# A two-layer gated cross-attention block: attention in groups of two batches instead of four, rows kept on chip, tile work spread over the steps; down product of the experts in two parts, weights staged in two buffers

## The chip, the core and the metric

The kernel runs on one core of a Trainium2 chip. TensorE (PE) multiplies into eight PSUM banks; VectorE (DVE), ScalarE (ACT) and GpSimd (POOL) do the elementwise work; SyncE (SP) issues nearly all DMAs. The engines run their own instruction streams in order and wait for each other by semaphores. The metric is device time in microseconds, median of the timed runs.

## What is computed

Two layers on x of (32, 100, 512), with a context of (32, 361, 512). Layer 0 adds a summary of the context and a mixture of 16 experts (top 2, capacity 256); layer 1 is attention over the context's 361 rows and the batch's own 100 rows, and a feed-forward layer whose operands are rounded in blocks of 32. Cut to what the change touches:

```python
# layer 0, experts: buf (16, 256, 512) holds the tokens sent to each expert
g = silu(einsum('ech,ehi->eci', buf, w_gate)); u = einsum('ech,ehi->eci', buf, w_up)
expert_out = einsum('eci,eih->ech', g * u, w_down)      # i = 352
x2 = x1 + topk_w[0] * expert_out[slot 0] + topk_w[1] * expert_out[slot 1] + ...
# layer 1, attention of one batch, all 512 wide, one head; n = layernorm(x2)
q = n @ wq; k = concat(ctx, n @ wk); v = concat(ctx, n @ wv)
x3 = x2 + tanh(g) * (softmax(q @ k.T / sqrt(512)) @ v) @ wo
# layer 1, feed-forward: weights rounded once per block of 32
gate, up = mx_dequant(gate_w), mx_dequant(up_w)         # (2048, 512) each
```

## The kernel before

The stages run one after the other, each a block with a barrier: summary, routing with the shared expert, experts (`expert_phase`), attention (`attention_phase`), feed-forward (`mx_phase`). Products of near-float32 precision are made of three bf16 products (`PAIRS`): each operand is split into a high part, copied by ScalarE, and a low part, the rest, subtracted by VectorE or POOL. Hence the pairs `_hi` and `_lo` everywhere: ScalarE copies a PSUM bank to the high half, VectorE subtracts it for the low half, and only then may TensorE use the tile and the bank again.

**Experts.** `part(t, k)` runs for 16 experts. Weights of gate and up arrive in float32 in one buffer `gu_raw` and are split into `gu[k]` (two buffers): `split` on ScalarE (L1100) and on VectorE (L1194). TensorE does gate-up (three pieces m, L1279), transposes of the next slots, of a tile of `down2` and of a strip of wq, wk, wv, wo (L1254, L1262), and the down product (L1298), which waits for all three pieces of `hT`. SP reloads `gu_raw` for t+1 as soon as both splits of t are done. VectorE also rounds the `down2` tile (`mx_piece`).

**Attention.** Written out in full in Python for 32 batches. A *step* is one batch b; a *group* is NB = 4 batches, whose rows share one projection to q and k (`project`: eight products of 128 x 400, L1856, alternating over banks 4 and 5). TensorE's step is attend(b-1), score(b), turn_tile, output(b-1), turn_prob(b), turn_rows(b+4), new_values(b+1), and after the group's last batch project(t+1). For each batch the rows of the stage before are loaded into `xin` (two buffers), POOL gathers the two experts' rows into `fetched` by indirect DMA, VectorE adds them (`gathered`, L1675) and takes `moments`, POOL makes the reciprocal root (`norm`), VectorE normalizes. The sum x2 is sent to DRAM (`send_x2`) and read back into `xres` for the residual `add` (L1772).

Beside that, attention rounds and transposes 32 tiles of 128 x 512 of gate_w and up_w for the last stage, four in each group: VectorE's `tile_blocks` (L93 to L97), `tile_divided` (L1704), `tile_step` (L1710, L1713), `tile_rounded` (L1717); POOL's `scale_tile` (L1557, L1560); TensorE's `turn_tile` (L1933), one in each step; ScalarE's `tile_hi` and VectorE's `tile_lo` (L1722). VectorE does three tiles of a group between the eight pieces of `project_lo` (`beside`), the fourth in the first two steps. POOL's `values` (L1539) makes the low half of the context rows.

## Time and profile before

| | |
|---|---|
| median of three timed runs | 2226.33 us (2224.66 to 2232.59) |
| profiled execution, its own time | 2248.14 us |
| its span, first to last instruction | 2246.0 us |
| busy: PE, DVE, ACT, POOL | 1926.8, 1467.6, 574.6, 814.1 us |
| mean granted clock of TensorE | 0.936 of 2.4 GHz |
| attention, from 823.8 us to about 1428 us of the span | 27% of the span |

"Busy" is the time in which an engine executes at least one instruction. A row of the waits says who waited, for whom, how long in total, how often, and the longest. In a timeline, the figure in brackets is the idle time of the engine just ahead of the row and what ended it; "issue" means that no releaser is shown. A row with xN merges N instructions.

### The profile page before, as it was taken

What the parts mean: (1) busy time and instruction counts of PE and PEld (TensorE: products, weight loads), DVE (VectorE), ACT (ScalarE), POOL (GpSimd) and SP (SyncE); (2) the same over time, 40 slices, a digit from 0 to 9 for tenths busy, and PEclk for the clock granted to TensorE, in tenths of its full rate; (3) what the DMA queues carried; (4) which work ended last, traced back from release to release, by engine and by line L of the source; (5) the groups of instructions that cost most, each with busy time, mean ns of one, the idle gap of its engine ahead of it and who ended that gap; (6) DMA issues with size and microseconds to landing.
All of it is one profiled execution on the core that took longest, in us unless ns stands there. A gap on an engine that the chain in (4) does not pass through costs nothing. (4 is left out here: it accounts for less than half of the span.)

```text
span 2246.0 us, 34744 instructions
## 1 busy us (share of the span) xinstructions
PE 1926.8 (86%) x12227; PEld 1110.2 (49%) x12303; DVE 1467.6 (65%) x2539; ACT 574.6 (26%) x1085; POOL 814.1 (36%) x665
## 2 busy tenths in 40 slices
PE   3527988989788855798988999599999999999998
PEld 1214555455566733565655667344444444444443
DVE  1076577652578855677876776377777777777774
ACT  0121231221466632232323323111111111111110
POOL 0154424430232333564644544033333333333332
PEclk8757999999899987999999999799999999999999
DMA  9572412211788853987979885233333233332322
GB/s 308 185 251 96 141 52 103 88 49 35 246 259 269 273 168 105 216 145 160 196 159 199 142 177 137 84 85 71 70 65 75 61 70 70 70 65 61 70 63 50
DMA packets 367985, 291.31 MB, mean 130 GB/s; under 512 B 250054, under 2 KB 278726, under 8 KB 367632
## 3 DMA queue, kind: packets, MB, share of 16 engines
q1 hardware_dynamic: 357744, 268.51, 47.3%
q0 software_dynamic: 10144, 21.53, 3.8%
q8 instruction: 59, 0.97, 0.2%
q14 instruction: 38, 0.31, 0.1%
HBM read 170.87 MB, written 66.90 MB: 106 GB/s over the span
## 5 line engine op out<-in xcount | busy, mean ns | idle before, releaser
L2211 PE MATMUL bank<-gateT,xqT 128*128 128x512 bf16 x1150 | 268.7, 383 | 25.9 <-DMA xqT<-mxb 21.0
L2211 PE MATMUL bank<-upT,xqT 128*128 128x512 bf16 x1200 | 275.7, 379 | 0.0
L2225 PE MATMUL bank<-downT,mhT 128*128 128x512 bf16 x1200 | 269.6, 382 | 6.6 <-DMA mhT<-hb 6.6
L2092 POOL TENSOR_TENSOR hq<-hr,hscale 128x1024 f32<-128x1024 f32 x50 | 95.6, 1912 | 292.8 <-DVE hr L2173 292.8
L2211 PEld LDWEIGHTS bank<-gateT,xqT 128*128 128x128 bf16 x1200 | 118.1, 99 | 167.9 <-DMA xqT<-mxb 21.1
L2225 PEld LDWEIGHTS bank<-downT,mhT 128*128 128x128 bf16 x1200 | 118.0, 98 | 150.4 <-DMA mhT<-hb 7.1
L2211 PEld LDWEIGHTS bank<-upT,xqT 128*128 128x128 bf16 x1200 | 117.6, 98 | 142.1 <-issue 1.0
L1856 PE MATMUL bank<-xgT,wT 128*128 128x400 bf16 x768 | 148.5, 359 | 35.3 <-DVE qT L1748 34.0
L2163 DVE TENSOR_TENSOR hraw<-mact,bank 128x512 f32<-128x512 f32 x100 | 68.3, 683 | 129.8 <-ACT mact L2126 129.8
L2126 ACT ACTIVATE mact<-bank 128x512 f32<-128x512 f32 x100 | 59.2, 592 | 325.5 <-PE bank L2211 325.5
L1279 PE MATMUL bank<-xsT,gu 128*128 128x256 bf16 (+1 forms) x1152 | 130.1, 275 | 0.9 <-DVE xsT L1203 0.8
L1856 PEld LDWEIGHTS bank<-xgT,wT 128*128 128x128 bf16 x768 | 79.5, 104 | 103.5 <-DVE qT L1748 36.8
L2095 POOL TENSOR_TENSOR hb<-hq,hb 128x1024 bf16<-128x1024 f32 x50 | 106.5, 2130 | 64.8 <-ACT hb L2122 64.8
L1279 PEld LDWEIGHTS bank<-xsT,gu 128*128 128x128 bf16 (+1 forms) x1152 | 116.8, 107 | 16.7 <-issue 6.3
L878 PE MATMUL bank<-xT,gs 128*128 128x384 bf16 (+3 forms) x720 | 116.2, 314 | 9.9 <-DVE hs L706 8.9
L1539 POOL TENSOR_TENSOR V<-arow,V 128x512 bf16<-128x512 f32 (+1 forms) x96 | 115.8, 1232 | 5.3 <-ACT V L1615 5.3
L878 PE MATMUL bank<-xT,us 128*128 128x384 bf16 (+3 forms) x720 | 111.0, 305 | 0.0
L1913 PE MATMUL bank<-wT,oT 128*100 128x512 bf16 x384 | 91.6, 390 | 22.4 <-issue 21.2
L894 PE MATMUL bank<-ds_,hsT 128*128 128x512 bf16 (+1 forms) x440 | 103.2, 385 | 1.5 <-issue 0.6
L2122 ACT ACTIVATE hb<-hq 128x1024 bf16<-128x1024 f32 x50 | 52.8, 1055 | 180.7 <-POOL hq L2092 180.7
L878 PEld LDWEIGHTS bank<-xT,gs 128*128 128x128 bf16 (+1 forms) x720 | 71.9, 103 | 49.3 <-issue 17.5
L636 ACT ACTIVATE sg<-bank 128x384 f32<-128x384 f32 (+3 forms) x60 | 26.1, 436 | 269.4 <-PE bank L878 269.4
(254 smaller groups left out, 3501.3 us busy)
## 6 DMA issues: line engine op xcount, KB each, us to landing
crow<-in_ctx SPq DMA_DIRECT2D x32, 512.0 KB
arow<-in_ctx SPq DMA_DIRECT2D x32, 512.0 KB
gu_raw<-in_L_ffn_w_gate SPq DMA_DIRECT2D x16, 704.0 KB
gu_raw<-in_L_ffn_w_up SPq DMA_DIRECT2D x16, 704.0 KB
slots_d<-zeros SPq DMA_DIRECT2D x4, 2048.0 KB
xs<-slots_d SPq DMA_DIRECT2D x16, 512.0 KB
down_raw<-in_L_ffn_w_down SPq DMA_DIRECT2D x16, 512.0 KB
eout_d<-eo SPq DMA_DIRECT2D x32, 256.0 KB, 2.1
```

What stands on the lines that cost most here:

```text
L878: ins = pe.matmul(bank[2 * (q % 2) + v][0:rows_, 0:tn * P].rearrange("r (t q) -> r t q", q=P), w_[:, w, c, i0:i0 + rows_], xT[:, t0:t0 + t ...
L894: ins = pe.matmul(bank[4 + j % 3][:, :], hT[0:rows_, a, c, j * P:(j + 1) * P], ds_[0:rows_, w, c, :], start=n == 0, stop=n == 17)
L1279: ins = pe.matmul(bank[(k + m) % 2][0:rows, u * CAP:(u + 1) * CAP], gu[k][:, w, u, c, i0:i0 + rows], xsT[k][:, a, c, :], start=n == 0, sto ...
L1539: pool.tensor_tensor(v[0:rows, r, LO, :], rows_of[0:rows, r, :], v[0:rows, r, HI, :], ALU.subtract).then_inc(v_lo, 1)
L1856: ins = pe.matmul(bank[4 + q % 2][:, 0:NB * S], wT[:, h, c, w, (q % DC) * P:(q % DC + 1) * P], xgT[u][:, a, c, :], start=n == 0, stop=n == 11)
L1913: ins = pe.matmul(bank[3][0:S, :], oT[:, a, c, :], wT[:, h, c, WO, :], start=n == 0, stop=n == 11)
L2092: pool.tensor_tensor(blocks(hq[j][:, :]), blocks(hr[:, :]), wide(hscale[:, :], MXB), ALU.mult).then_inc(hdq_done, 1)
L2095: pool.tensor_tensor(hb[j][:, LO, :], hq[j][:, :], hb[j][:, HI, :], ALU.subtract).then_inc(hq_lo, 1)
L2126: act.activation(act_g[v][:, :], bank[v][:, :], ACT.Silu).then_inc(silu_done, 1)
L2163: dve.tensor_tensor(hraw[:, v * D:(v + 1) * D], act_g[v][:, :], bank[2 + v][:, :], ALU.mult).then_inc(h_done, 1)
L2211: ins = pe.matmul(bank[2 * u + v][:, :], xqT[k][:, a, c, :], w[:, h, c, i0:i0 + D], start=n == 0, stop=n == 11)
L2225: ins = pe.matmul(bank[6 + k][:, :].rearrange("p (r q) -> p r q", r=4), hT[j][:, a, c, :], downT[:, h, 2 * j + c // 4:16:4, c % 4, :], sta ...
```

## The change

In the experts, `gu_raw` becomes two buffers, the load of t+2 is issued where that of t+1 was, and the down product is made in two parts: the first two pieces of `hT` for both halves of the slots, then the third.

In attention NB is 2: sixteen projections of 128 x 200 columns over four banks instead of eight of 128 x 400 over two. The rows live in a ring of eight buffers `xrow`: loaded, summed, normalized, and used for the residual in place; x2 no longer goes to DRAM. `fetched` has two buffers from the start, and no other tile lends space. Tile n belongs to step n on every engine (three source buffers, two for the rounded tile), and `beside` is gone. `project_lo` stands ahead of the gathered adds instead of behind them. `tile_divided(b+1)` stands at the head of VectorE's step, `tile_step(b+1)` ahead of `pT`'s low half, `tile_rounded(b+1)` and `tile_blocks(b+2)` at the step's end.

```diff
-        gu_in, down_in = [sem(f"gu_in{n}") for n in range(2)], sem("down_in")
+        gu_in, down_in = [[sem(f"gu_in{k}{n}") for n in range(2)] for k in range(2)], sem("down_in")
...
-                def load_w(t):
+                def load_w(t, k):
                     for n, w in enumerate((w_gate, w_up)):
-                        sp.dma_start(gu_raw[:, n, :, :],
+                        sp.dma_start(gu_raw[k][:, n, :, :],
                                      w[bass.ds(t, 1), :, :].rearrange("a (c p) i -> p (a c) i", p=P)
-                                     ).then_inc(gu_in[n], 16)
+                                     ).then_inc(gu_in[k][n], 16)
...
-                load_w(0)
+                load_w(0, 0)
...
+                load_w(1, 1)
                 sp.wait_ge(xs_ps, 2)
                 load_xs(1)
 
                 def part(t, k):
-                    if not last_of(t, E):
+                    if not isinstance(t, int) or t < E - 2:
 
                         sp.wait_ge(gu_hi, 2 * t + 2)
                         sp.wait_ge(gu_lo, 2 * t + 2)
-                        load_w(t + 1)
+                        load_w(t + 2, k)
+                    if not last_of(t, E):
                         sp.wait_ge(dn_hi, t + 1)
                         sp.wait_ge(dn_lo, t + 1)
...
-                    pe.wait_ge(hT_hi, 3 * t + 3)
-                    pe.wait_ge(hT_lo, 3 * t + 3)
                     pe.wait_ge(dn_lo, t + 1)
-                    for s in range(2):
-                        if later(t, 1):
-                            pe.wait_ge(eo_done, 2 * t + s - 1)
-                        n = 0
-                        for c, (_, rows) in enumerate(IC):
-                            for a, w in PAIRS:
-                                ins = pe.matmul(bank[4 + s][:, :], hT[0:rows, a, c, s * P:(s + 1) * P],
-                                                dn[0:rows, w, c, :], start=n == 0, stop=n == 8)
-                                n += 1
-                        ins.then_inc(out_ps, 1)
+                    for c0, c1 in ((0, 2), (2, 3)):
+                        pe.wait_ge(hT_hi, 3 * t + c1)
+                        pe.wait_ge(hT_lo, 3 * t + c1)
+                        for s in range(2):
+                            if later(t, 1) and c0 == 0:
+                                pe.wait_ge(eo_done, 2 * t + s - 1)
+                            for c in range(c0, c1):
+                                rows = IC[c][1]
+                                for n, (a, w) in enumerate(PAIRS):
+                                    ins = pe.matmul(bank[4 + s][:, :], hT[0:rows, a, c, s * P:(s + 1) * P],
+                                                    dn[0:rows, w, c, :], start=c == 0 and n == 0,
+                                                    stop=c == 2 and n == 2)
+                            if c1 == 3:
+                                ins.then_inc(out_ps, 1)
                 repeat(pe, Steps(pe, None), E, part, unroll=2, tail=2)
                 mx_turn(E - 1)
...
-    NB = 4
+    NB = 2
...
+    RING = 8
...
-        pick = [sb(f"apick{n}", [S, 4], U32) for n in range(NB)]
-        lead_x = [crow[1][0:S, n, :] for n in range(2)]
...
+        xrow = [sb(f"xrow{k}", [S, D]) for k in range(RING)]
...
-        xres = [sb(f"xres{k}", [S, D]) for k in range(2)]
         xn = sb("axn", [S, D])
...
+        def row_of(n):
+            return xrow[n % RING][:, :]
...
+                def load_x(n):
+                    if n >= RING:
+                        sp.wait_ge(x3_out[n % 2], 16 * ((n - RING) // 2 + 1))
                         apart(sp)
...
+                    sp.dma_start(row_of(n), xs_d[n * S:n * S + S, :]).then_inc(x_in[n % RING], 16)
...
+                for b in range(B):
+                    if b + 6 < B:
+                        load_pick(b + 6)
+                    if b + 5 < B:
+                        load_x(b + 5)
+                    if b + 3 < B:
+                        load_tile(b + 3)
+                    if b == 0:
+                        turn_keys(1)
+                        load_ctx(3)
+                    if b + 2 < B:
+                        turn_keys(b + 2)
+                    if b + 4 < B:
+                        load_ctx(b + 4)
+                    if b >= 1:
+                        send(b - 1)
+                send(B - 1)
                 for k in range(2):
...
-                        if inside(b + AHEAD, B):
-                            norm(b + AHEAD, 1 - k)
-                        if i == 1:
...
-                            scale_tile(t, 3)
-                        if i == 3 and not last_of(t, GR):
-                            for n in range(3):
-                                scale_tile(t + 1, n)
...
+                for b in range(B):
+                    if b >= 1:
+                        scale_tile(b)
+                    if b == 0:
+                        values(1)
+                    if b + 2 < B:
+                        values(b + 2)
+                    if b + AHEAD + 1 < B:
+                        fetch(b + AHEAD + 1)
+                    if b + AHEAD < B:
+                        norm(b + AHEAD)
 
             @block.scalar
...
-                            project_lo(t + 1)
-                repeat(dve, st, GR, part, unroll=2, head=GR)
...
+                    if b >= 1:
+                        attended_lo(b - 1)
+                    if b + 1 < B:
+                        tile_divided(b + 1)
+                    dve.wait_ge(s_ps, b + 1)
...
+                        norm(b + NB)
+                    inverse(b)
+                    if b + 1 < B:
+                        tile_step(b + 1)
+                    dve.wait_ge(pT_hi, b + 1)
+                    dve.tensor_tensor(pT[:, LO, 0:2, :].rearrange("p c s -> p (c s)"), bank[7][:, 0:2 * S],
+                                      pT[:, HI, 0:2, :].rearrange("p c s -> p (c s)"), ALU.subtract)
...
+                    if b + NB < B:
+                        rows_lo(b + NB)
+                    tile_lo(b)
+                    if b >= 1:
+                        add(b - 1)
+                    if i == NB - 1 and t + 1 < GR:
+                        project_lo(t + 1)
+                    if b + AHEAD < B:
+                        gathered(b + AHEAD)
+                        moments(b + AHEAD)
+                    if b + 1 < B:
+                        tile_rounded(b + 1)
+                    if b + 2 < B:
+                        tile_blocks(b + 2)
                 attended_lo(B - 1)
...
-                def project(t, u):
+                def project(t):
+                    u = t % 2
                     pe.wait_ge(xg_hi, t * NB + NB)
                     pe.wait_ge(xg_lo, t * NB + NB)
+                    if t >= 1:
+                        pe.wait_ge(w_lo, t * NB)
                     for q in range(8):
-                        if q >= 2 or later(t, 1):
-                            pe.wait_ge(qk_lo, t * 8 + q - 1)
-                        if q < 2 and later(t, 1):
-                            pe.wait_ge(w_lo, t * TILES - 1 + q)
+                        if q >= 4:
+                            pe.wait_ge(qk_lo, t * 8 + q - 3)
+                        if q == 3 and t >= 1:
...
                             for a, h in PAIRS:
-                                ins = pe.matmul(bank[4 + q % 2][:, 0:NB * S],
+                                ins = pe.matmul(bank[4 + q % 4][:, 0:NB * S],
...
+                for b in range(B):
+                    t, i = b // NB, b % NB
+                    if b >= 1:
+                        attend(b - 1)
+                    if i == 0:
+                        pe.wait_ge(qk_lo, t * 8 + 8)
+                    score(b)
+                    turn_tile(b)
+                    if b >= 1:
+                        output(b - 1)
+                    turn_prob(b)
+                    if b + NB < B:
+                        turn_rows(b + NB)
+                    if i == 0:
+                        new_values(b + 1)
+                    elif b + 1 < B:
+                        new_values(b + 1)
+                        project(t + 1)
```

VectorE, one step of attention: before, the second step of a group, whose head still belongs to the fourth tile (`awq` is the rounded tile, `awsrc` its source, `anmax` the row maximum that ScalarE's exponential needs, `amv` the moments).

```order
L93 TENSOR_REDUCE awamax<-awsrc 128x16
L95 TENSOR_SCALAR awscale<-awamax 128x16
L97 RECIPROCAL awinv<-awscale 128x16
L1704 TENSOR_TENSOR awq<-awsrc,awinv 128x512
L1759 TENSOR_TENSOR oT<-bank,oT 128x400
L1797 TENSOR_REDUCE anmax<-bank 100x1
L1800 TENSOR_SCALAR anmax<-anmax 100x1
L1754 TENSOR_TENSOR Vn<-bank,Vn 100x512
L1690 TENSOR_SCALAR axn<-xin,amv,arstd 100x512
L1764 RECIPROCAL arinv<-aesum 100x1
L1766 TENSOR_SCALAR grinv<-arinv,gains 100x1
L1807 TENSOR_TENSOR pT<-bank,pT 128x200
```

After, the corresponding place, the same in every step:

```order
L93 TENSOR_REDUCE awamax<-awsrc 128x16
L95 TENSOR_SCALAR awscale<-awamax 128x16
L97 RECIPROCAL awinv<-awscale 128x16
L1678 TENSOR_TENSOR oT<-bank,oT 128x400
L1641 TENSOR_TENSOR awq<-awsrc,awinv 128x512
L1719 TENSOR_REDUCE anmax<-bank 100x1
L1722 TENSOR_SCALAR anmax<-anmax 100x1
L1673 TENSOR_TENSOR Vn<-bank,Vn 100x512
L1622 TENSOR_SCALAR axn<-xrow,amv,arstd 100x512
L1684 RECIPROCAL arinv<-aesum 100x1
L1686 TENSOR_SCALAR grinv<-arinv,gains 100x1
L1647 TENSOR_SCALAR awsrc<-awq 128x512
```

The scales of the next tile still stand at the end of the step before; the division moved behind `oT` and is now between `oT` and the maximum in each step, and the two operations of `tile_step` (the first of them is the last row) come ahead of `pT`.

VectorE, the end of a group, where the projection's low halves are made. Before:

```order
L1772 SCALAR_TENSOR_TENSOR xres<-bank,grinv,xres 100x512
L1675 SCALAR_TENSOR_TENSOR xin<-fetched,apick,xin 100x512 x2
L1681 BN_STATS astats<-xin 100x6
L1683 BN_AGGR amv<-astats 100x2
L1748 TENSOR_TENSOR qT<-bank,qT 128x400
L93 TENSOR_REDUCE awamax<-awsrc 128x16
L95 TENSOR_SCALAR awscale<-awamax 128x16
L97 RECIPROCAL awinv<-awscale 128x16
L1748 TENSOR_TENSOR qT<-bank,qT 128x400
L1704 TENSOR_TENSOR awq<-awsrc,awinv 128x512
```

After:

```order
L1660 TENSOR_TENSOR upT<-bank,upT 128x4x128
L1692 SCALAR_TENSOR_TENSOR xrow<-bank,grinv,xrow 100x512
L1668 TENSOR_TENSOR qT<-bank,qT 128x200 x4
L1668 TENSOR_TENSOR nkT<-bank,nkT 128x200 x4
L1605 SCALAR_TENSOR_TENSOR xrow<-fetched,apick,xrow 100x512 x2
L1612 BN_STATS astats<-xrow 100x6
L1614 BN_AGGR amv<-astats 100x2
L1655 TENSOR_TENSOR awq<-awq,awsrc 128x512
L93 TENSOR_REDUCE awamax<-awsrc 128x16
L95 TENSOR_SCALAR awscale<-awamax 128x16
```

The eight subtractions moved ahead of the gathered adds and have no tile work between them; the rounding of one tile stands behind the adds and moments.

TensorE, one expert, from the gate-up product to the down product. Before:

```order
L1279 MATMUL bank0<-xsT1,gu1 128x256 x24
L1279 MATMUL bank1<-xsT1,gu1 96x256 x24
L1245 MATMUL bank2<-identb,xs 128x128 x8
L1245 MATMUL bank3<-identb,xs 128x128 x8
L1254 MATMUL bank6<-ident,edq 128x128 x4
L1262 MATMUL bank7<-ident,esquare 128x128 x4
L1298 MATMUL bank4<-dn,hT 128x512 x9
L1298 MATMUL bank5<-dn,hT 128x512 x9
```

After:

```order
L1280 MATMUL bank0<-xsT1,gu1 128x256 x24
L1280 MATMUL bank1<-xsT1,gu1 96x256 x24
L1246 MATMUL bank2<-identb,xs 128x128 x8
L1246 MATMUL bank3<-identb,xs 128x128 x8
L1255 MATMUL bank6<-ident,edq 128x128 x4
L1263 MATMUL bank7<-ident,esquare 128x128 x4
L1300 MATMUL bank4<-dn,hT 128x512 x6
L1300 MATMUL bank5<-dn,hT 128x512 x6
L1300 MATMUL bank4<-dn,hT 128x512 x3
L1300 MATMUL bank5<-dn,hT 128x512 x3
```

The 18 products of the down stage are the same ones; their third piece moved to the end, with a wait of its own.

## Rows read from the trace of the kernel before

**Rows 1.** Windows: busy us (count) of each engine, granted clock, DMA share, GB/s.
```profile
865.10:891.50 26.40, 23.16 (x108) 12.19 (x109) 16.21 (x32) 5.85 (x12) 5.42 (x6) 0.84 0.32 101
891.50:1382.30 490.80, 435.84 (x3686) 302.49 (x3684) 356.36 (x693) 161.21 (x364) 251.83 (x249) 0.96 0.88 171
```

**Rows 2.** Timeline of one expert: start, duration, engine, line, operation, [idle before].
```profile
713.50 8.03 PE L1279 MATMUL bank<-xsT,gu 128*128 128x256 bf16 x72
...
716.98 0.42 DVE L1216 TENSOR_TENSOR h<-act_g,bank 128x256 f32<-128x256 f32 x1 [2.52 <-ACT act_g L1139]
...
724.50 3.84 PE L1298 MATMUL bank<-dn,hT 128*128 128x512 bf16 x17 [1.20 <-ACT hT L1144]
724.60 3.40 DVE L1194 TENSOR_TENSOR gu<-gu_raw,gu 128x1408 bf16<-128x1408 f32 x2
...
728.24 3.99 PE L1279 MATMUL bank<-xsT,gu 128*128 128x256 bf16 x35
```

**Rows 3.** Timeline of TensorE: gate-up of experts 1 and 15, first and last of 15.
```profile
592.93 8.02 PE L1279 MATMUL bank<-xsT,gu 128*128 128x256 bf16 x72
...
803.48 8.02 PE L1279 MATMUL bank<-xsT,gu 128*128 128x256 bf16 x72
```

**Rows 4.** Waits of ScalarE, 576 to 822 us: total, times, longest.
```profile
ACT gu L1100 <- DMA gu_raw<-in_L_ffn_w_gate: 8.7, 12, 1.3
```

**Rows 5.** Waits, 890 to 1420 us, in attention.
```profile
DVE xres L1772 <- issue: 34.7, 12, 7.9
...
PE bank L1856 <- DVE qT L1748: 30.8, 6, 8.5
...
DVE xin L1675 <- DMA xin<-xs_d: 19.9, 13, 3.6
```

**Rows 6.** Timeline of TensorE: the one projection without a stall.
```profile
1363.95 16.40 PE L1856 MATMUL bank<-xgT,wT 128*128 128x400 bf16 x96
```

**Rows 7.** Timeline of one step of attention, from one attend to the next.
```profile
1037.08 0.56 PE L1886 MATMUL bank<-pT,V 128*128 128x100 bf16 x9
...
1038.70 0.42 DVE L1710 TENSOR_SCALAR awsrc<-awq 128x512 uint32<-128x512 uint32 x1
...
1039.62 0.69 DVE L1717 TENSOR_TENSOR awq<-awq,awsrc 128x512 f32<-128x512 f32 x1
...
1040.39 1.26 POOL L1557 TENSOR_TENSOR awq<-awq,awsrc 128x512 f32<-128x512 f32 x1 [2.76 <-DVE awq L1717]
...
1041.62 0.62 PE L1933 MATMUL bank<-ident,awq 128*128 128x128 f32 x4
1041.80 1.05 POOL L1560 TENSOR_TENSOR awq<-awq,awscale 128x512 f32<-128x512 f32 x1
...
1044.67 0.52 PE L1924 MATMUL bank<-ident,prob 100*128 100x100 f32 x4
...
1045.83 0.37 DVE L1807 TENSOR_TENSOR pT<-bank,pT 128x200 bf16<-128x200 f32 x1 [1.26 <-ACT pT L1655]
...
1047.96 0.56 PE L1886 MATMUL bank<-pT,V 128*128 128x100 bf16 x9
...
1048.12 1.53 DVE L1675 SCALAR_TENSOR_TENSOR xin<-fetched,apick,xin 100x512 f32<-100x512 f32 x2
...
1050.58 0.65 DVE L93 TENSOR_REDUCE awamax<-awsrc 128x16 f32<-128x512 f32 x1
...
1051.14 0.57 POOL L396 TENSOR_TENSOR arstd<-arstd,apower 100x1 f32<-100x1 f32 x1
...
1051.76 2.75 DVE L1704 TENSOR_TENSOR awq<-awsrc,awinv 128x512 f32<-128x512 f32 x1
```

**Rows 8.** Timeline of VectorE: its first work in attention.
```profile
837.91 1.54 DVE L1675 SCALAR_TENSOR_TENSOR xin<-fetched,apick,xin 100x512 f32<-100x512 f32 x2 [17.12 <-DMA fetched<-eout_d,apick]
```

**Rows 9.** The page's part 6: issues by POOL, median us to landing.
```profile
fetched<-eout_d,apick POOLq DMA_INDIRECT x60, 7.3
```

**Rows 10.** Window from the maximum's scale to the inverse, same step.
```profile
1042.50:1044.56 2.06, 2.06 (x11) 1.23 (x10) 2.02 (x5) 0.74 (x2) 2.06 (x3) 1.00 0.00 0
```

526 lines of the change are left out of this document (195 added, 331 removed).

## Prediction

> **What bounds the kernel now.** I read the windows of the stages first, then the timeline of one expert, then the waits and the timeline of attention. The profiled execution took 2248.1 us, 1.0% above the 2226.3 us median of the three timed runs; the sum below is a difference against its span, and I apply it to the median. The edits lie in the expert stage and in attention. In the long middle of attention, from the first score (batch 0) to that of batch 28, TensorE is busy 436 of 490.8 us and VectorE 356 [rows 1]: TensorE sets the time, and about 55 us of it are stalls.
>
> An expert's cycle is a loop through VectorE. Gate-up starts at 713.50; the first `h` follows at 716.98; VectorE then works through to the end of the two weight splits at 724.60 + 3.40 = 728.00; the next gate-up starts at 728.24 [rows 2]. The down product, which waited 1.20 us, ended together with the splits. That is 14.74 us, while the 14 cycles from 592.93 to 803.48 average 15.04 [rows 3]. ScalarE waited 8.7 us in 12 pieces for gate weights [rows 4]; that is the likely cause of the longer cycles.
>
> In attention the third product of a projection waited 30.8 us in 6 pieces for `qT`: its PSUM bank is freed late because VectorE comes late. VectorE itself waited 34.7 us before the residual add (no releaser is shown; the add also needs the reload of `xres`) and 19.9 us for `xin` [rows 5]. Without stalls a projection costs TensorE 16.2 us (the row of 16.40 less its last latency [rows 6]) and a batch 10.9 (1037.08 to 1047.96 [rows 7]): 59.8 for four batches. They average 490.8 / 7 = 70.1.
>
> **Experts.** SP issues the load for t+2 where it issued that for t+1, behind the same waits, so no transfer comes later and weights are there a cycle early. ScalarE's waits go and the cycle falls to 14.74, less about 0.1 because the down product's earlier end brings POOL's work forward: 14 x (15.04 - 14.65) = 5.5 us. The split down product removes TensorE's 1.20 us, but the next gate-up still waits for the splits at 728.00, so within the loop that buys nothing. After the last expert only output follows: 12 of the 18 products (3.84 / 18 = 0.21 each) move ahead of the wait, -2.5. With 0.5 for the first cycle: **-8.5**. Bounds: -4 (the longer cycles have another cause and only the end gains) and -13 (the VectorE loop shrinks by as much again).
>
> **Start of attention.** Project(0) needed four batches' rows and began at 865.1 [rows 1]; now it needs two. VectorE's first gathered add was at 837.91 [rows 8]; I keep that. POOL now has `scale_tile(0)`, `values(0)` (three operations of about 1.15, between the 1.05 and 1.26 of [rows 7]) and `norm(0)` (estimated 1.7) ahead of fetch(2), so it issues from about 843. A gather lands 7.3 us after its issue [rows 9], the second at about 852. Add and moments take 2.46 (1048.12 to 1050.58 [rows 7]); norm, transpose, copy and subtraction another 3. Project(0) starts near 857.5, 7.7 earlier. From there to the first score it took 26.4 us at a granted clock of 0.84 [rows 1]; now with half the columns (8.2 us at the full 2.4 GHz, 16.4 at 1.2 GHz, from [rows 6]) and no tile work on VectorE between: 13, new_values included. **-21**, bounds -16 and -24.
>
> **Tail behind batch 28.** Sixteen projections of 200 columns replace eight of 400, and one of the sixteen falls here: +8.2, with 3.8 for the steps that still have tile and row work: **+12**, bounds +9 and +14.
>
> **Middle: fourteen pairs of batches.** TensorE's columns stay the same: 8.2 us per projection. Twice the weight loads I cost at nothing, hidden under the products: nine 100-column products with their loads lasted 0.56 us (row 1047.96 [rows 7]), at most 0.062 each, and one of 200 columns needs 16.2 / 192 = 0.084. Two row transfers per batch disappear with SP's waits for them, and `project_lo` now stands ahead of the gathered adds. I take the stalls of [rows 5] as gone.
>
> What is late next is the tile. Before, three tiles of four were rounded on VectorE during the projection and scaled on POOL well ahead. Now `tile_rounded(b+1)` ends VectorE's step b, POOL's `scale_tile(b+1)` follows, and TensorE's `turn_tile(b+1)` stands ahead of `output(b)` and of the transpose of the probabilities. Let R be the end of tile_rounded. From [rows 7]: that transpose at 1044.67 to `pT` at 1045.83 is 1.16; to the gathered add at 1048.12, 2.29; adds and moments 2.46; rounding 0.69 (row 1039.62): 6.6. POOL first ends the norm's power at 1051.71, which is R + 0.44; its two tile operations (1040.39 to 1042.85) and 0.1 bring the tile to R + 3.0; tile to transpose is 3.05 (1041.62 to 1044.67). A step without projection is 6.6 + 6.05 = **12.65**, against 10.9 before. With one: 6.05, then 3.29 to the projection (1044.67 to 1047.96), 8.15, last copies 0.7, 2.46, 0.69: **21.3**. A pair is 33.95.
>
> VectorE adds to this. Between R and the maximum that releases ScalarE's exponential it now has the next tile's scales, `oT` and `tile_divided`, and POOL is always in scale_tile and values at that moment. The tile_divided of 1051.76, which met values, took 2.75 us where it is an operation of the size of the 0.69 one [rows 7]; it sat through two POOL operations. Arriving at R + 2.5, with POOL's second tile operation ending at R + 2.9 and values behind it, the same loss ends it at R + 4.6, and the exponential at R + 6.2. Maximum's scale, Vn, norm and inverse then take 2.0 [rows 10] (0.5 more beside POOL) and tile_step 0.9 (0.42 twice, row 1038.70): VectorE takes up `pT` at R + 8.3, not 7.4. Step: 8.3 + 2.29 + 2.46 + 0.69 = 13.75. With the projection, which also waits for tile_lo: start R + 10.1, end 18.25, next R at 22.05. **Pair 35.8; 14 pairs 501; +10.4** against 490.8. Low bound 33.95 (-15.5). High bound: the loss takes one more POOL operation each time, pair 37.75 (+37.7).
>
> The Trainium skill, page "SBUF — State Buffer", section "Who interferes with whom", says that a VectorE operation with two SBUF inputs contends with a GpSimd operation that reads SBUF, and whoever issues first keeps the shared ports for that instruction. By that rule tile_divided would pass at R + 2.9. The row of 2.75 us bears out the contention but not the single instruction.
>
> **Sum.** -8.5 - 21 + 12 + 10.4 = -7: **2219 us**. Within 0.5% (11 us) a measurement of this kernel can hardly tell a change from none.
>
> **Rivals.**
> 1. Forecast (0.36). Projection stalls turn into tile stalls of 2 to 3 us in every step; start and experts gain, the tail loses.
> 2. One POOL operation is waited out, not two (0.27). tile_divided ends near R + 3.6, VectorE's work fits ahead of `pT`, a step is 12.8, a pair 34.3, 14 pairs 480 (-10.6), sum -28: 2198. For it: it is only the arrival that decides, and by the order it differs from before. Against: the 2.75.
> 3. Slower (0.24). tile_divided waits out three in most steps, the exponential ends past R + 7 and TensorE waits a second time, before the probabilities: pair 37.75, sum +20: 2247. It decides from a pair of 36.9 up. TensorE's halts in every step lowering the granted clock would cost the same way.
> 4. The tile chain does not bind (0.05). Pair 2 x 10.9 + 8.2 = 30, 14 pairs 420, sum -88: 2138. Against: the order puts rounding right ahead of its use.
> 5. The expert edits do nothing (0.08), the cycles being long for another reason: 2228.
>
> **Range and chances.** All but rival 4 and the outer edges of 2 and 3: 2192 to 2247. Faster: 2, 4 and a little of 1: 0.40. Slower: 3 and a little of 1: 0.26. Same: 0.34. The forecast's own range is 2208 to 2232.
>
> **What the profile after would show.** Expert gate-ups 14.6 to 14.8 apart, no wait of ScalarE for `gu_raw`, the next gate-up just behind VectorE's second split. Project(0) about 16 and the first score about 30 us earlier in the span than now (8.5 of it from the experts). Pairs of 35.8: TensorE waiting 2 to 3 us ahead of the tile transposes in nearly every step and hardly inside a projection; POOL's `awq` directly behind VectorE's; VectorE's `awq<-awsrc,awinv` at 1.5 to 2.8 us; the DMA share in the middle below today's 0.88 [rows 1]. I am wrong if TensorE finds its tiles ready, if it still stalls in projections, if gathered rows land late, or if `awq<-awsrc,awinv` stays near 0.7 us.

## The result, and the profile after

| | before | changed |
|---|---|---|
| first comparison, median | 2229.46 us (4 runs, 2224.66 to 2236.08) | 2252.47 us (4 runs, 2247.67 to 2258.99) |
| ratio, 95% interval | | 1.010 (1.0066 to 1.0134) |
| profiled execution, and its span | 2248.14 us, 2246.0 us | 2247.67 us, 2245.8 us |

The change makes the kernel 1.0% slower. 2219 was forecast, with a range that ended at 2247. In later comparisons before had a median of 2233.39 us (23 runs), against which it is 0.9%. The two profiled executions are equally long, which misleads: that of before lies above each of its four timed runs, that of the changed kernel is the shortest of its four. So the spans can't be compared as totals. The stages can be, but each figure is one execution of each kernel, and one stage of before differs much from execution to execution, as the experiments show.

The timeline of TensorE in the changed kernel, gate-up of experts 0, 1 and 15 (the second row cut off by the window), answers to [rows 3]:

```profile
572.13 10.09 PE L1280 MATMUL bank<-xsT,gu 128*128 128x256 bf16 x72 [0.83 <-DVE xsT L1204]
...
588.62 1.58 PE L1280 MATMUL bank<-xsT,gu 128*128 128x256 bf16 x13 [1.25 <-DVE gu L1195]
...
793.38 8.02 PE L1280 MATMUL bank<-xsT,gu 128*128 128x256 bf16 x72 [0.74 <-DVE gu L1195]
```

After the first, gate-ups are (793.38 - 588.62) / 14 = 14.63 us apart, against 15.04, and VectorE's split ends the short wait ahead of them, as forecast. Windows of the changed kernel: experts, start of attention, scores of batches 0 to 28, tail (columns as in [rows 1]).

```profile
565.00:813.90 248.90, 221.59 (x1808) 173.47 (x1824) 189.90 (x304) 149.68 (x240) 70.42 (x48) 0.97 0.80 254
813.90:858.68 44.78, 14.12 (x116) 12.23 (x117) 18.64 (x35) 7.41 (x18) 22.43 (x26) 0.60 0.67 155
858.68:1368.45 509.77, 448.56 (x4357) 359.61 (x4356) 395.34 (x747) 170.30 (x420) 266.37 (x250) 0.95 0.63 144
1368.45:1427.50 59.05, 51.69 (x523) 41.05 (x521) 40.95 (x82) 18.19 (x45) 19.27 (x18) 1.00 0.20 45
```

The start and the tail of before (its middle, 490.8 us, is in [rows 1]):

```profile
823.80:891.56 67.76, 26.84 (x124) 14.68 (x125) 29.72 (x57) 9.59 (x19) 28.84 (x34) 0.63 0.50 133
...
1382.34:1427.60 45.26, 42.64 (x420) 32.00 (x417) 21.72 (x50) 14.71 (x35) 11.37 (x10) 1.00 0.31 71
```

The start of attention is 23.0 us shorter, the middle 19.0 longer, the tail 13.8 longer. VectorE is busy 39 us more in the middle (395.3 against 356.4). Behind the tail the kernels are alike (818.4 and 818.3 us). Ahead of the experts, where nothing was changed, the changed kernel's execution happens to be 4.7 us shorter (first gate-up at 572.13 against 576.83).

Waits of the changed kernel in the middle, which answer to [rows 5] (858 to 1420 us of the span):

```profile
ACT prob L1583 <- DVE anmax L1722: 104.6, 32, 3.7
...
PE bank L1861 <- POOL awq L1498: 64.3, 29, 2.5
```

The six waits inside a projection are gone (1.6 us are left), as are the waits for `xin` and `xres`. In their place TensorE waits 2.2 us for the tile in 29 of 32 steps. How that comes about is seen in one step of the timeline; `awq` is the rounded tile, L1655 its rounding, L95 the scales of the tile after it.

```profile
1001.40 0.66 DVE L1655 TENSOR_TENSOR awq<-awq,awsrc 128x512 f32<-128x512 f32 x1
...
1002.23 0.57 POOL L395 TENSOR_TENSOR arstd<-arstd,apower 100x1 f32<-100x1 f32 x1
...
1002.69 1.38 DVE L95 TENSOR_SCALAR awscale<-awamax 128x16 f32<-128x16 f32 x1
1002.79 1.25 POOL L1495 TENSOR_TENSOR awq<-awq,awsrc 128x512 f32<-128x512 f32 x1
...
1004.18 1.05 POOL L1498 TENSOR_TENSOR awq<-awq,awscale 128x512 f32<-128x512 f32 x1
1004.39 0.57 DVE L1678 TENSOR_TENSOR oT<-bank,oT 128x400 bf16<-128x400 f32 x1
1004.89 0.89 DVE L1641 TENSOR_TENSOR awq<-awsrc,awinv 128x512 f32<-128x512 f32 x1
1005.18 4.01 POOL L1477 TENSOR_TENSOR V<-arow,V 128x512 bf16<-128x512 f32 x3
...
1005.28 0.66 PE L1861 MATMUL bank<-ident,awq 128*128 128x128 f32 x4 [2.48 <-POOL awq L1498]
1005.77 4.44 PE L1841 MATMUL bank<-wT,oT 128*100 128x512 bf16 x12
...
1006.67 0.65 ACT L1583 ACTIVATE prob<-bank,anmax 100x461 f32<-100x461 f32 x1 [3.69 <-DVE anmax L1722]
...
1008.42 1.05 DVE L1647 TENSOR_SCALAR awsrc<-awq 128x512 uint32<-128x512 uint32 x1
```

Two things are to be seen. First, the scale operation on 128 x 16 elements takes 1.38 us. It starts while GpSimd's norm still runs (to 1002.80) and ends, at 1004.07, with GpSimd's next operation (1004.04). Second, the output product of twelve matmuls (L1841) takes 4.44 us. In another step of the same kernel it takes 2.75:

```profile
933.32 0.66 PE L1861 MATMUL bank<-ident,awq 128*128 128x128 f32 x4 [2.48 <-POOL awq L1498]
933.81 2.75 PE L1841 MATMUL bank<-wT,oT 128*100 128x512 bf16 x12
```

The granted clock tells them apart: 0.68 from just before the slow product to its end, 1.00 over the whole step that holds the fast one.

```profile
1005.20:1010.50 5.30, 5.22 (x22) 3.10 (x23) 4.60 (x9) 0.73 (x2) 5.10 (x5) 0.68 0.57 127
...
928.20:941.70 13.50, 11.02 (x111) 8.37 (x108) 13.05 (x24) 4.72 (x11) 9.58 (x9) 1.00 0.54 119
```

Over the kernel the output product is busy 110.3 us against 91.6 before, for the same 384 matmuls:

```profile
L1841 PE MATMUL bank<-wT,oT 128*100 128x512 bf16 x384 | 110.3, 449 | 1.2 <-ACT oT L1553 1.2
```

The halt ahead of the transposes is 2.48 us in both steps, so its length does not say which of the two follows. Between the scores of batches 0 and 28, and without the first step, ten of the thirteen steps without a projection take about 15.26 us instead of 13.57, and four of the fourteen with one take 22.87 or 23.02 instead of 21.4 to 21.8.

Theory: VectorE's and GpSimd's chain for the tile makes TensorE stand still in each step, and after many of these halts TensorE runs part of its work at the lower clock. Rivals: VectorE's total work is the limit, whatever the tile does; or the long operations and the low clock have nothing to do with the halts.

### The profile page after: what moved, and what is told of

It reads as the page before. It is cut to its first block and busy times, and to the rows that moved or that the text cites. A ratio compares the mean times of both kernels' runs of the same rounds, so it can differ in the third digit from the quotient of the medians.

```text
span 2245.8 us, 36387 instructions
## 1 busy us (share of the span) xinstructions
PE 1933.5 (86%) x12995; PEld 1174.0 (52%) x13071; DVE 1514.7 (67%) x2603; ACT 582.7 (26%) x1149; POOL 830.2 (37%) x665
## 5 line engine op out<-in xcount | busy, mean ns | idle before, releaser
L1780 PE MATMUL bank<-xgT,wT 128*128 128x200 bf16 x1536 | 135.9, 251 | 1.6 <-DVE xgT L1628 1.3
L1780 PEld LDWEIGHTS bank<-xgT,wT 128*128 128x128 bf16 x1536 | 132.6, 98 | 7.8 <-issue 5.1
L1477 POOL TENSOR_TENSOR V<-arow,V 128x512 bf16<-128x512 f32 (+1 forms) x96 | 127.8, 1356 | 13.1 <-ACT V L1547 13.1
L1841 PE MATMUL bank<-wT,oT 128*100 128x512 bf16 x384 | 110.3, 449 | 1.2 <-ACT oT L1553 1.2
L393 POOL TENSOR_SCALAR arstd<-amv 100x1 f32<-100x1 f32 x32 | 15.1, 473 | 234.4 <-DVE amv L1614 234.4
```

What stands on the lines that cost most here:

```text
L1477: pool.tensor_tensor(v[0:rows, r, LO, :], rows_of[0:rows, r, :], v[0:rows, r, HI, :], ALU.subtract).then_inc(v_lo, 1)
L1780: ins = pe.matmul(bank[4 + q % 4][:, 0:NB * S], wT[:, h, c, w, (q % DC) * P:(q % DC + 1) * P], xgT[u][:, a, c, :], start=n == 0, stop=n == 11)
L1841: ins = pe.matmul(bank[3][0:S, :], oT[:, a, c, :], wT[:, h, c, WO, :], start=n == 0, stop=n == 11)
```

## The experiments

### What the profile leaves open, and the two halves of the change

The kernel before, unchanged, profiled a second time.

> The kernel before, unchanged, for a second profile. The first profile of it took 2248 us against timed runs of 2225 to 2236, and its span (2246.0) equals that of the changed kernel (2245.8) although the timed medians are 23 us apart. Theory A: the first profile fell on an execution with a lower granted clock (0.936), and a second one shows a span near 2228 with a clock of 0.94 or more in attention; the middle (score 0 to score 28) then lasts clearly less than 490.8 us. Theory B: profiling itself costs this kernel some 20 us and the second profile again spans about 2246. Ratio 1.00 in either case.

Median 2239.38 us (10 runs, 2225.93 to 2250.20), ratio 1.003 (0.9991 to 1.0064). The profiled execution took 2249.49, next to the longest of the ten; its span was 2247.5 at a clock of 0.938, and its middle 497.0 us instead of 490.8. Theory A fails. The size is that of theory B, but profiling is not shown to be the cost: another of the ten executions, not profiled, took 2250.20. Where an execution of before is long or short, five traces tell together, this one, that of before and those of the three kernels below whose attention is that of before. Their middles, with the same instructions, last 490.8, 497.0, 487.8, 480.0 and 488.1 us. The shortest (expert split alone) against [rows 1]:

```profile
890.27:1370.32 480.05, 435.39 (x3686) 303.31 (x3684) 358.41 (x693) 160.97 (x364) 252.46 (x249) 0.96 0.89 175
```

TensorE works as long as in [rows 1]; it waits less. Its stalls inside the projection for `qT` come to 14.6 us in that execution, to 30.8 in [rows 5] and to 36.4 in the second profile, and VectorE's waits for `xres` to 22.6, 34.7 and 43.7:

```profile
PE bank L1858 <- DVE qT L1750: 14.6, 5, 4.5
```

That execution took 2233.70 us, as much as the median of before. So the 490.8 us of the profile of before are about 11 us above what this execution shows (an estimate from one trace). What makes these stalls long in one execution and short in another is open.

The expert edits alone (both of them in the kernel before), and the changed kernel with the old expert stage:

> The kernel before with the edits of the expert stage alone (two staging buffers, down product in two parts). Theory A: these edits are worth what the changed kernel's profile shows for the stage, 5.2 us, so -4 to -7 us, ratio 0.997 to 0.998, with gate-ups 14.65 apart on average instead of 15.04. Theory B (the edits do nothing, the stage is limited elsewhere): within 2 us of the kernel before.

> The changed kernel with the old expert stage. Theory A (the two parts add up, attention is slower by itself): 5 us more than the changed kernel, so 23 + 5 = 28 us above the kernel before, ratio 1.012, pairs of batches 36.4 us. Theory B (the expert edits do the harm, by how they leave the chip or its weights in memory): ratio below 1.005.

Experts alone: 2227.61 us, ratio 0.997 (0.9942 to 0.9998). Attention alone: 2255.94 us, ratio 1.012 (1.0083 to 1.0157); against the same 2233.39 us that is -5.8 and +22.6. The sum is +16.8, against +19 for the changed kernel: the attention edits do the harm. The second expectation of +28 was too high; the trace of attention alone has a middle of 504.2 us where the changed kernel, with the same attention, has 509.8, as the lower clock falls on fewer steps.

The two expert edits apart, one profile each:

```diff
-                    pe.wait_ge(hT_hi, 3 * t + 3)
-                    pe.wait_ge(hT_lo, 3 * t + 3)
...
+                    for c0, c1 in ((0, 2), (2, 3)):
+                        pe.wait_ge(hT_hi, 3 * t + c1)
+                        pe.wait_ge(hT_lo, 3 * t + c1)
```

> The kernel before with the down product in two parts and the single staging buffer. Theory A (the cycle is the loop through VectorE, and its excess over 14.74 is ScalarE's wait for gate weights): the wait ahead of the down product shrinks from 24 to a few us, but another takes its place, and gate-ups 1 to 15 stay 15.0 apart (210.5 us in all). Theory B (the down product's wait was on the path): 14.7 or less apart.

> The kernel before with two staging buffers for the gate and up weights and the down product in one part. Theory A: ScalarE no longer waits for gate weights, gate-ups 1 to 15 are 14.65 to 14.75 apart (205 to 206.5 us in all against 210.5), all that both edits give in this stage. Theory B (both edits are needed, because the down product's wait holds up the next gate-up): 14.9 or more.

From gate-up 1 to gate-up 15 the trace shows 210.5 us before (210.3 in the second profile), 209.4 with the split alone, 206.5 with the second staging buffer alone, and 204.8 with both. The split alone removes the wait ahead of the down product and another takes its place, as ScalarE still waits for weights. Waits with the split alone:

```profile
ACT gu L1100 <- DMA gu_raw<-in_L_ffn_w_gate: 40.6, 13, 31.2
PE bank L1279 <- DVE gu L1194: 17.3, 15, 1.9
```

With the second buffer alone:

```profile
ACT gu L1102 <- DMA gu_raw<-in_L_ffn_w_gate: 30.8, 1, 30.8
...
PE bank L1300 <- ACT hT L1146: 16.5, 16, 1.7
```

The buffer gives 4.0 us of the 5.7. The split gives 1.1 to 1.7 within the loop, where I had it at nothing. That can be told from one trace each, since this stretch repeats: within 0.2 us in the two traces of before, and to 204.7 or 204.8 in each trace with both edits.

### The clock

Eight products that nobody reads fill TensorE's wait for the tile:

```diff
-                    pe.wait_ge(w_dq, n + 1)
                     if n >= 2:
                         pe.wait_ge(w_lo, n - 1)
+                    if n >= 1:
+                        for _ in range(8):
+                            pe.matmul(bank[4 + n % 2][:, :], wT[:, HI, 0, WQ, 0:P], wT[:, HI, 0, WK, :],
+                                      start=True, stop=True)
+                    pe.wait_ge(w_dq, n + 1)
```

> The changed kernel with eight more products of 128 x 512 (0.21 us each at the full clock, 1.7 us) on TensorE in each step, in the time in which it now waits for the tile; their result is overwritten. Theory A (the granted clock falls because TensorE stands still for 2.2 us in each step): the output product goes back to 2.75 us in every step, its busy time from 110 to 88 to 92 us, and the kernel becomes 10 to 25 us faster although it does more. Theory B (the clock falls in any case, or for another reason): the output product keeps 105 us or more and the kernel takes the same time or longer by up to 20 us.

2237.91 us (10 runs), ratio 1.002 (0.9997 to 1.0043): 14.6 us below the changed kernel's median, with 248 matmuls more. What is left of the wait for the tile is 0.6 us a step. The output product takes 88.1 us in all, and the granted clock is 1.00 from the first score (862.18) to beyond that of batch 28 (1353.08):

```profile
L1841 PE MATMUL bank<-wT,oT 128*100 128x512 bf16 x384 | 88.1, 379 | 1.2 <-ACT oT L1553 1.2
```

```profile
862.36:1366.80 504.44, 484.98 (x4689) 375.37 (x4688) 408.74 (x771) 174.81 (x430) 273.74 (x257) 1.00 0.63 148
```

Its steps are regular: 13.57 us without a projection, 21.77 with one, 35.34 a pair, and 490.9 from score 0 to score 28. In the changed kernel steps of 13.57 and 15.26 us, and of 21.37, 21.77 and 22.87, follow each other without a fixed order and add up to 509.8. That the halts lower the clock is thus shown, as the other engines did the same in the same time (VectorE busy 395.5 us from score 0 to score 28 for 395.3, GpSimd 266.6 for 266.4): it costs 18.9 us of the middle in this execution, 13.3 in that of attention alone (504.2), and 14.6 us in the medians. Which halts are followed by the lower clock, and why not all, is open.

### What is right behind the tile

The tile's transposes moved behind the output product:

```diff
                     score(b)
-                    turn_tile(b)
                     if b >= 1:
                         output(b - 1)
+                    turn_tile(b)
```

> The changed kernel with one change on TensorE: the four transposes of the tile stand behind the output product instead of ahead of it. Theory A (only the tile is late): the output product runs in the time that is now waited, the 64 us of waiting vanish, about 2170 to 2190 us. Theory B (VectorE's oT, delayed by 1.2 us in each step by the scale operation that stands still beside GpSimd's, ends 0.3 us ahead of the tile, 1004.96 against 1005.23, and is right behind it): TensorE waits for oT instead, about 55 us in all, and the time falls by less than 15 us, to 2238 to 2252.

2241.84 us (10 runs), ratio 1.0047 (1.0016 to 1.0077): 10.6 us below the changed kernel. TensorE now waits for VectorE's oT (no releaser is shown; in one step oT's low half ends at 1006.92 and the product starts at 1007.02):

```profile
PE bank L1841 <- issue: 59.4, 28, 2.3
```

Theory B, then: the tile is not alone in being late; VectorE is late for oT by nearly as much. The clock still falls in part of the steps (13.32 or 15.0 us without a projection), and the output product takes 98.2 us in all.

### VectorE beside GpSimd

Rounding ahead of the gathered adds, GpSimd's tile operations ahead of its norm (first GpSimd, then VectorE):

```diff
-                    if b >= 1:
-                        scale_tile(b)
...
                     if b + AHEAD + 1 < B:
                         fetch(b + AHEAD + 1)
+                    if b + 1 < B:
+                        scale_tile(b + 1)
                     if b + AHEAD < B:
                         norm(b + AHEAD)
...
+                    if b + 1 < B:
+                        tile_rounded(b + 1)
                     if b + AHEAD < B:
                         gathered(b + AHEAD)
                         moments(b + AHEAD)
-                    if b + 1 < B:
-                        tile_rounded(b + 1)
```

> The changed kernel with VectorE's rounding of the next tile moved ahead of the gathered adds, and GpSimd's two tile operations moved from the head of its step to between the gathers and the norm. Theory A (TensorE's stall before the tile transposes, 64 us, is the tile's own chain, and the granted clock falls because of these stalls and costs 20 us more in the output product): the wait for the tile falls below 10 us, the output product goes back from 110 to about 90 us busy, a pair of batches takes 31 to 33 us instead of 36.4, and the kernel takes 2180 to 2200 us. Theory B (VectorE's own work, 28.7 us of a pair of 38, is the real limit and the tile wait only covers it): TensorE waits for oT, pT or the probabilities instead, a pair stays at 35 to 36.5 us and the kernel within 10 us of the changed one.

2317.78 us (6 runs), ratio 1.039 (1.035 to 1.0423). The tile is in time, and the kernel is 65 us slower than the changed one. The scale operation meets GpSimd's values instead and takes 2.61 us, the gathered adds, which meet the tile operations, 1.18 instead of 0.75, and oT and with it the output product come 4 us late:

```profile
L95 DVE TENSOR_SCALAR awscale<-awamax 128x16 f32<-128x16 f32 x30 | 78.3, 2610 | 1.1
L1605 DVE SCALAR_TENSOR_TENSOR xrow<-fetched,apick,xrow 100x512 f32<-100x512 f32 x60 | 70.8, 1180 | 10.4 <-DMA fetched<-eout_d,apick 9.4
```

The step shows how long it stands (from 1109.23 to 1111.90, beside the end of the norm and two of the three values):

```profile
1109.06 0.57 POOL L395 TENSOR_TENSOR arstd<-arstd,apower 100x1 f32<-100x1 f32 x1
1109.23 2.67 DVE L95 TENSOR_SCALAR awscale<-awamax 128x16 f32<-128x16 f32 x1
1109.61 3.37 POOL L1477 TENSOR_TENSOR V<-arow,V 128x512 bf16<-128x512 f32 x3
...
1112.90 4.24 PE L1841 MATMUL bank<-wT,oT 128*100 128x512 bf16 x12 [3.71 <-issue]
```

TensorE now waits 100 us in all ahead of the output product, and that product's busy time rises to 132.2 us. My expectation missed: I moved one meeting away and made a worse one.

The scale operations moved instead, behind `tile_step`, where GpSimd is mostly between two jobs:

```diff
                     if b + 1 < B:
                         tile_step(b + 1)
+                    if b + 2 < B:
+                        tile_blocks(b + 2)
...
                     if b + 1 < B:
                         tile_rounded(b + 1)
-                    if b + 2 < B:
-                        tile_blocks(b + 2)
```

> The changed kernel with VectorE's three operations on the scales of the tile after next moved from the end of the step to behind the two operations of tile_step. GpSimd is then between two jobs. Theory A (VectorE stands still beside GpSimd's tile operations): the scale operation falls from 1.35 to below 0.5 us, oT and the division come some 2 us earlier, the division meets GpSimd instead and takes 1.5 to 2.5 us, the maximum comes about 1 us earlier; but TensorE still waits for the tile (about 2 us a step), so the time falls by 0 to 15 us. Theory B (the scale operation is slow by itself): it stays at 1.35 us wherever it stands and the kernel does not change or is slower because pT comes later.

2269.94 us (4 runs), ratio 1.017 (1.0125 to 1.0206). The scale operation falls to 0.29 us, and the division, at 2.06, now meets the tile operations:

```profile
L1641 DVE TENSOR_TENSOR awq<-awsrc,awinv 128x512 f32<-128x512 f32 x31 | 63.7, 2056 | 0.0
...
L95 DVE TENSOR_SCALAR awscale<-awamax 128x16 f32<-128x16 f32 x30 | 8.8, 293 | 1.0
```

So the operation is not slow by itself. But TensorE's wait for the tile is no shorter (71.1 us). The maximum comes 1.2 us earlier after the score, as expected; pT's low half does not. It stands behind the scale operations, and behind the second operation of tile_step, which beside the values takes 1.21 us instead of 0.43; it comes up to 0.9 us later, and the kernel is 17 us slower, not faster.

Both moves together:

> The kernel with the rounding early (2318 us) and in addition the scale operations moved as in the kernel of the run before. Theory A (the rounding early was right for the tile, and lost only because the scale operation, 2.6 us beside GpSimd's values, held up oT): oT is then in time for the output product, TensorE's wait of 100 us ahead of it falls below 20, a pair of batches takes 31 to 34 us and the kernel 2170 to 2215 us. Theory B (VectorE meets GpSimd for the same total wherever its operations stand): the waits move to pT or the maximum, a pair stays above 36 us and the kernel above 2245 us.

2236.27 us (10 runs), ratio 1.002 (1.0000 to 1.0043): 16 us below the changed kernel and level with before. The output product is down to 88.4 us, and the waits for the tile are 11.8: where the halts ahead of the tile are nearly gone, the clock's cost is gone too, without any filling. The forecast of 31 to 34 us a pair was wrong: 12.66 + 22.72 = 35.4, because VectorE now works without a gap outside the projection, and the normalization takes 1.56 us beside GpSimd's values.

GpSimd's values cut to 16 of 512 columns:

```diff
-                    pool.memset(V[k][:, 2, :, :], 0.0).then_inc(const_set, 1)
+                    pool.memset(V[k][:, :, :, :], 0.0).then_inc(const_set, 1)
...
-                        pool.tensor_tensor(v[0:rows, r, LO, :], rows_of[0:rows, r, :], v[0:rows, r, HI, :],
-                                           ALU.subtract).then_inc(v_lo, 1)
+                        pool.tensor_tensor(v[0:rows, r, LO, 0:16], rows_of[0:rows, r, 0:16],
+                                           v[0:rows, r, HI, 0:16], ALU.subtract).then_inc(v_lo, 1)
```

> The changed kernel with GpSimd's three subtractions of each batch (the low halves of the values) cut to 16 of their 512 columns, so that the low halves of the other columns are left out of the result. GpSimd's two tile operations stay. Theory A (VectorE's operations last longer only while a GpSimd operation on SBUF runs): the normalization goes from 1.02 to 0.55 us and the first operation of tile_step from 1.04 to 0.42; the scale operation, which meets the tile operations, keeps 1.35; TensorE's wait for the tile remains and the kernel gains 5 to 20 us. Theory B (the long durations belong to these operations in their new places): they keep them, and the time does not change.

2244.97 us (10 runs, 2237.28 to 2248.86), 7.5 below the changed kernel, whose shortest run of four lies within that range: the gain is not as sure as the durations. The operations that met the values fall, the one that meets the tile operations does not, nor does TensorE's wait (62.1 us):

```profile
L95 DVE TENSOR_SCALAR awscale<-awamax 128x16 f32<-128x16 f32 x30 | 40.5, 1351 | 1.0
...
L1650 DVE TENSOR_SCALAR awsrc<-awsrc 128x512 f32<-128x512 f32 x31 | 20.5, 663 | 1.1
...
L1622 DVE TENSOR_SCALAR axn<-xrow,amv,arstd 100x512 f32<-100x512 f32 x30 | 19.0, 634 | 0.0
...
L1647 DVE TENSOR_SCALAR awsrc<-awq 128x512 uint32<-128x512 uint32 x31 | 12.9, 417 | 0.0
```

The normalization was 1.02 us and the first operation of tile_step 1.04. The second (L1650) rose from 0.43 to 0.66, which I did not expect. It now runs beside GpSimd's issue of the gathers; but in the changed kernel it does so too in some steps (at 1009.51, the issue from 1009.39 to 1010.57) and keeps 0.43. The reason is open.

### A version that is faster than both

In the version with both moves VectorE is idle only between the projection's eight subtractions (0.66 us each). Here the rounding, the two gathered adds and the moments of a projection's step stand in these gaps, and the projection waits for the tile only at its second product:

```diff
                     for q in range(8):
+                        if 1 <= q <= len(between):
+                            between[q - 1]()
                         dve.wait_ge(qk_hi, t * 8 + q + 1)
...
+                        project_lo(t + 1, [lambda: tile_rounded(b + 1)] + ([
+                            lambda: gathered(n, slice(0, 1)), lambda: gathered(n, slice(1, 2)),
+                            lambda: moments(n)] if n < B else []))
...
-                    if t >= 1:
-                        pe.wait_ge(w_lo, t * NB)
                     for q in range(8):
+                        if q == 1 and t >= 1:
+                            pe.wait_ge(w_lo, t * NB)
```

> The kernel with the rounding early and the scale operations late (2236 us, pair 35.4), in which VectorE works without a gap outside the projection and stands idle for 0.66 us between two of the projection's eight subtractions. Here the rounding, the two gathered adds and the moments of a projection's step stand between these subtractions, and the projection waits for the tile's low half only at its second product. Theory A (VectorE's stream outside the projection is the bound now): some 4 us of it disappear in the gaps and the projection starts up to 1.6 us earlier, a pair takes 32 to 33.5 us and the kernel 2185 to 2210 us, faster than both kernels. Theory B (what stands between the subtractions frees the banks late): TensorE waits inside the projection again, a pair stays at 34.5 to 36 us, 2225 to 2245 us.

2205.60 us (6 runs, 2198.62 to 2209.78), ratio to the kernel before 0.986 (0.9827 to 0.9893), 1.4% faster than before, 47 us below the changed kernel and 31 below the version with both moves, which is what the filled gaps are worth. Theory A: the steps are 11.08 and 22.13 us, 33.2 a pair, 463.9 from score 0 to score 28, with the granted clock at 1.00:

```profile
870.50:1334.40 463.90, 430.18 (x4354) 347.01 (x4353) 395.12 (x753) 172.29 (x420) 275.54 (x255) 1.00 0.71 159
```

VectorE is as busy there as in the changed kernel (395.1 against 395.3 us). Not less work made it faster but the place of it. Of the 46 us that the middle is shorter than the changed kernel's, 18.9 are what the filled wait gave back by the clock alone.

## Why the prediction was wrong, step by step

**The basis.** I took the profiled execution of before as representative, shifted by 1%. It was not. By stages the profiles give -5.2 - 23.0 + 19.0 + 13.8 = +4.6 us for the change, the medians +19 to +23. Most of the 15 to 18 us between them can be placed. The middle of before lasted 490.8 us in that execution and 480.0 in the one that took as long as the median, which makes 11. And from the last gate-up to the first score the changed kernel took 65.3 us in its profiled execution, the shortest of four, and 68.1 to 69.7 in the traces of attention alone, the filled wait and the tile behind the output, which start attention in the same way: 3 to 4 more. Both are estimates from single traces. That a profiled execution is long or short for being profiled is not shown: with the old attention it was the longest or second longest of its kernel's runs three times, with the new one the shortest three times, in between five times and, in the version that is faster than both, the longest.

**Experts, -8.5.** 5.2 us came (from the first gate-up to the start of attention, 576.83 to 823.8 against 572.13 to 813.9). The cycle came out as forecast (14.63 for 14.65, [rows 3] for before), and but for 0.6 us the only wait left for `gu_raw` is the first. The -2.5 after the last expert did not come: from the last gate-up to the start of attention is 20.3 us before (803.48 to 823.8) and 20.5 after (793.38 to 813.9). Mis-sized by 3, most of it that end.

**Start of attention, -21.** Right: -23.0 in this profile, and some 3 us less in the other traces of this attention. From project(0) (846.39) to the first score it took 12.3 us for 13 forecast. The first score came 32.9 us earlier in the span (about 30 forecast), of which 4.7 come from the stages ahead of the experts, by chance.

**Tail, +12.** Right: +13.8.

**Middle, +10.4.** It was +19.0 against the profile of before, and about +30 against the shorter middle of 480.0. The mechanism was the one forecast: hardly a wait inside the projection, a wait of 2.2 us ahead of the tile's transposes in nearly every step, DMA share 0.63 for 0.88. Two terms inside it were off. The division did not sit through two GpSimd operations: it took 0.89 us and ended at R + 3.72 (R = 1002.06), not R + 4.6, so the exponential ended at R + 5.3 (1007.32), not R + 6.2 (which only as its end follows from R + 4.6). In its place VectorE's scale operation stood for 1.35 us in each step, a wait that my sum does not have, and tile_step's first operation for 1.04, which I had at 0.42. The errors do not quite cancel: the filled kernel, whose clock does not fall, shows a pair of 35.34 where I had 35.8, and 490.9 us where I had 501, so the waits by themselves were priced 10 us too high. The step that failed is **the sum of the middle, which has no term for the granted clock**: I named halts that lower the clock in one sentence, under the third rival, and gave them a price only there. They cost 18.9 us of the middle (509.8 against 490.9; 13.3 in the second trace), more than the whole forecast for it, and 14.6 us of the median. The second failure, nearly as large, is the basis: the sum counts from a middle of 490.8 us that is some 11 us too long. Without the clock's cost the kernel takes 2238 us, which my range holds; but 2219 is missed even so, by 19 us.

**Rival 3** had the sign and nearly the size (2247), but not its mechanism: the division does not wait out three operations, the exponential is not past R + 7, and the pair is 36.4, not 37.75. Only its last sentence, on the clock, was borne out. Rival 2's place was right (the division ends near R + 3.6) and its time was not.

In the changed kernel tile_step's first operation ended at 1009.47, 0.3 us behind the last of the values (1009.19). The scale operation began beside the norm and ended just behind the whole of the next GpSimd operation (1004.07 and 1004.04); with the rounding early it lasted 2.67 us, beside the end of the norm and two of the values. The Trainium skill, page "SBUF — State Buffer", section "Who interferes with whom", says that the one that issues first holds the shared ports for its whole instruction, and also that tensor_scalar operations with one SBUF input can enter a mode that takes both ports, while tensor_reduce does not. The rows agree on which operations suffer: the scale, the normalization and tile_step are tensor_scalar operations, and the reduction ahead of the scale keeps 0.68 us, though it too runs beside the norm. I had counted the division alone, which is the part of the page that I used. The rows do not agree on a single instruction: the scale operation outlasts more than one in both kernels.

## What to carry to other kernels

Before a profiled execution serves as the base of a sum, compare its time with the timed runs, and where it lies apart take a second trace: the stage that differs between them is the one whose waits can't be taken at their size. When a change replaces a few long halts of TensorE by a short one in each step, price the clock as well as the halts: read the same product's duration in the trace before and after a halt, and if there are two, the halt costs the difference too. Where VectorE and GpSimd share the work of a step, list which operations of one lie beside which of the other before moving any: the small ones, moved in front of a critical one, are as dear as the large ones. And where one engine works without a gap in one step and waits between the pieces of another, put the work into those gaps.

## What the runs showed of the hardware

- VectorE's scale operation on 128 x 16 elements takes 0.17 us alone, 1.35 beside GpSimd's tile operations and 2.61 beside its values. How long it stands follows from the GpSimd operations beside it and not from its size (the 0.17 are from the version with both moves).
- Operations of VectorE that read PSUM kept their durations beside the same GpSimd work: oT 0.57 us (0.55 with both moves), the maximum 0.64, Vn 0.68 in the changed kernel, with one SBUF operand or none.
- TensorE became faster by being given 248 matmuls more: the granted clock over the middle rose from 0.95 to 1.00, and a matmul of the output product fell from 449 to 379 ns.
- Executions of one kernel spread by 1.4% (before: 2213 to 2244 us in 22 runs, and 2247 in one more), and the profiled one need not lie in their middle. In five traces of the same attention code its middle took 480 to 497 us, TensorE's busy time 435 to 436 in the shortest, in [rows 1] and in the longest: the difference is waiting.
